# Two layer norms of a decoder block: ScalarE's root and VectorE's reciprocal in place of GpSimd's power, and a new order of the rows

## What was changed

In the first norm and in the one ahead of the cross attention, GpSimd's power is replaced by a square root on ScalarE (in place) and a reciprocal on VectorE. The first norm's roots stand behind ScalarE's four diagonal products (`diag`). In the second norm, VectorE writes the first group's normed rows ahead of the second group's statistics. An activation that asks for the root's table is put in front of the scan's last output copy, and the one that asks for the exponential's comes behind the second root. TensorE's transposes of the second group (`queries(1)`) and their copy on ScalarE move from in front of the loop into its first steps. Later norms keep GpSimd's power.

```diff
@@ gpsimd
-            pool.wait_ge(pool_own, 1)
-            for h in range(2):
-                pool.wait_ge(lnv_ready, 2 * h + 2)
-                nc.gpsimd.tensor_tensor(lnr[:, h, :, :].rearrange("p a b -> p (a b)"),
-                                        lnv[:, h, :, :].rearrange("p a b -> p (a b)"),
-                                        neg_half[:, :], ALU.pow).then_inc(lnr_ready, 1)
...
             products(NC - 1)
-            for i in range(2):
-                inverse_roots(i, i)
@@ scalar
+            def first_roots(h):
+
+                act.wait_ge(lnv_ready, 2 * h + 2)
+                nc.scalar.activation(lnv[:, h, :, :], lnv[:, h, :, :], ACT.Sqrt).then_inc(root_ready, 1)
+
+            def second_roots(g):
+
+                act.wait_ge(var_ready, g + 1)
+                nc.scalar.activation(var[:, g * GB:(g + 1) * GB], var[:, g * GB:(g + 1) * GB],
+                                     ACT.Sqrt).then_inc(root_ready, 1)
...
             for m in range(4):
                 nc.scalar.activation(diag[:, m, :], ident[:, :], ACT.Identity,
                                      scale=cols_s[:, 2 + m:3 + m]).then_inc(diag_ready, 1)
+            for h in range(2):
+                first_roots(h)
             act.wait_ge(bias_ps, 1)
...
+            nc.scalar.activation(small[:, 4:5], ones[:, 0:1], ACT.Sqrt)
             outputs_out(NC - 1)
...
             act.wait_ge(small_ready, 1)
+            second_roots(0)
+            queries_out(0)
+            second_roots(1)
             nc.scalar.activation(small[:, 5:6], small[:, 1:2], ACT.Exp)
-            queries_out(0)
-            queries_out(1)
             for s in range(STEPS):
                 if 1 <= s <= NP:
                     full_out(HALVES * (s - 1) + 1)
+                if s == 1:
+                    queries_out(1)
@@ vector
+            def reciprocals(dst, src, n, ready):
+
+                dve.wait_ge(root_ready, n)
+                nc.vector.reciprocal(dst, src).then_inc(ready, 1)
...
             for h in range(2):
+                reciprocals(lnr[:, h, :, :], lnv[:, h, :, :], h + 1, lnr_ready)
                 dve.wait_ge(lnr_ready, h + 1)
...
-                settle()
-                stats(xs, b0, b1)
                 if g == 0:
+                    settle()
+                    stats(xs, b0, b1)
                     aggregate(b0, b1)
                     variance(b0, b1)
-            normalise(qn, xs, 0, GB, 1, qn_ready)
-            aggregate(GB, B)
-            variance(GB, B)
-            normalise(qn, xs, GB, B, 2, qn_ready)
+            for g in range(NG):
+                b0, b1 = g * GB, (g + 1) * GB
+                if g:
+                    settle()
+                    stats(xs, b0, b1)
+                    aggregate(b0, b1)
+                    variance(b0, b1)
+                reciprocals(rs[:, b0:b1], var[:, b0:b1], 3 + g, rs_ready)
+                normalise(qn, xs, b0, b1, g + 1, qn_ready)
@@ tensor
             hq_project(0)
-            queries(1)
             pe.wait_ge(ctxp_ev, len(CTX_UNITS))
             for s in range(STEPS):
...
                 if s < NP:
                     positions(HALVES * s + 1)
+                if s == 0:
+                    queries(1)
```

More of the change, by code:

```diff
@@ L192, in layer @@
         rs_ready = sem("rs_ready")
+        root_ready = sem("root_ready")
         lnv_ready = sem("lnv_ready")
@@ L515, in _ @@
             nc.gpsimd.memset(ones[:, :], 1.0).then_inc(ones_ready, 1)
-            pool.wait_ge(pool_own, 1)
-            for h in range(2):
-                pool.wait_ge(lnv_ready, 2 * h + 2)
-                nc.gpsimd.tensor_tensor(lnr[:, h, :, :].rearrange("p a b -> p (a b)"),
-                                        lnv[:, h, :, :].rearrange("p a b -> p (a b)"),
-                                        neg_half[:, :], ALU.pow).then_inc(lnr_ready, 1)
             def inverse_roots(i, g):
                 pool.wait_ge(var_ready, i + 1)
+                pool.wait_ge(pool_own, 1)
                 nc.gpsimd.tensor_tensor(rs[:, g * GB:(g + 1) * GB], var[:, g * GB:(g + 1) * GB],
```

## What the kernel has to compute

```python
def _layernorm(x, axis=-1, eps=1e-05):
    m = jnp.mean(x, axis=axis, keepdims=True)
    v = jnp.var(x, axis=axis, keepdims=True)
    return (x - m) / jnp.sqrt(v + eps)
...
# attn: norms its input again, projects to q, k, v, beta, runs a delta-rule
# scan over the 128 tokens with an 8x8 state for each of 16 heads
x = x + _L0_attn_ref(_layernorm(x, axis=-1), ...)
# xattn: 16 heads, scores with relative positions, softmax, gated values
x = x + _L0_xattn_ref(_layernorm(x, axis=-1), ctx_1024, ctx_1024, mask, ...)
# ffn: 8 experts, two of them per token, and a shared one
x = x + _L0_ffn_ref(_layernorm(x, axis=-1), ...)
```

## Where the time went without the edit

| | |
|---|---|
| time, median of 3 runs | 316.87 us (316.0 to 317.38) |
| profiled execution | 318.48 us, its span 316.7 us |
| busy share of the span | PE 89%, DVE 68%, POOL 60%, ACT 56% |
| chain that ended last | PE 56%, DVE 27%, ACT 9%, POOL 3%, issue 3% |
| mean granted TensorE clock | 0.968 |

### Profiler output for the unedited kernel

One profiled execution on the slowest core, in us unless ns is written; L12 is line 12 of the kernel. 1 busy time (PEld: TensorE's weight loads), 2 busy tenths in 40 slices (PEclk: granted clock), 3 DMA queues, 4 the chain that ended last, 5 costly groups with the idle time before them and its releaser, 6 DMA issues.

```text
span 316.7 us, 7206 instructions
## 1 busy us (share of the span) xinstructions
PE 280.4 (89%) x2516; PEld 193.1 (61%) x2516; DVE 214.3 (68%) x866; ACT 176.8 (56%) x519; POOL 188.7 (60%) x207
## 2 busy tenths in 40 slices
PE   2985949899999849879999999986989999999997
PEld 0874415864456724457777777876866437944496
DVE  5479999999999475575566566985783476524311
ACT  3269624478555404389989898986572535123300
POOL 3129897996983032379788778898640199128600
PEclk9999788999999978999999999996899999999999
DMA  7920000000000353877466645574200760085001
GB/s 220 288 70 1 1 1 0 4 0 0 1 0 3 81 151 119 242 235 231 143 192 180 198 145 182 170 201 96 63 0 2 205 161 0 7 239 159 0 2 33
DMA packets 28261, 31.88 MB, mean 101 GB/s; under 512 B 5632, under 2 KB 20416, under 8 KB 28224
## 3 DMA queue, kind: packets, MB, share of 16 engines
q1 hardware_dynamic: 27936, 31.34, 33.9%
q10 hardware_dynamic: 288, 0.07, 0.1%
HBM read 20.94 MB, written 10.45 MB: 99 GB/s over the span
## 4 chain that ended last, share of the span: by engine, by line
PE 56%; DVE 27%; ACT 9%; POOL 3%; issue 3%; DMA 1%; DVEq 0%; POOLq 0%
PE ps L1646 8%; PE ps L1595 6%; PE ps L1629 6%; PE ps L1631 6%; PE ps L1543 5%; DVE ps L1085 5%; PE ps L1407 5%; DVE ps L1088 5%; PE ps L1522 5%; DVE ps L1077 4%; ACT region L876 4%; PE ps L1583 4%; DVE region L1094 4%; PE ps L1563 4%; PE ps L1469 2%
## 5 line engine op out<-in xcount | busy, mean ns | idle before, releaser
L876 ACT ACTIVATE region<-region,nmax 128x120 f32<-128x120 f32 x128 | 48.8, 385 | 6.6 <-DVE nmax L1185 6.6
L641 POOL TENSOR_TENSOR region<-region,maskadd 128x480 f32<-128x480 f32 x32 | 42.0, 1333 | 13.6 <-DMA region<-rel_rows 13.6
L1595 PE MATMUL ps<-hvo,region 120*128 120x128 f32 x256 | 34.8, 286 | 5.7 <-DVE region L1208 3.7
L1595 PEld LDWEIGHTS ps<-hvo,region 120*128 120x128 f32 x256 | 31.6, 196 | 8.4 <-DVE region L1208 4.9
L676 POOL TENSOR_TENSOR region<-region,hvo 128x512 f32<-128x512 f32 x22 | 27.4, 1269 | 15.4 <-DMA hvo<-pw_rows 13.1
L1306 DVE TENSOR_TENSOR region<-hk,ps 128x512 f32<-128x512 f32 x28 | 19.2, 685 | 24.8 <-ACT hk L888 24.8
L888 ACT ACTIVATE hk<-ps 128x512 f32<-128x512 f32 x28 | 16.7, 595 | 32.9 <-PE ps L1631 32.8
L656 POOL TENSOR_TENSOR region<-region,rden 128x480 f32<-128x480 f32 x32 | 32.0, 1000 | 2.5
L1085 DVE TENSOR_REDUCE ps<-ps 128x8 f32<-128x96 f32 x128 | 33.1, 259 | 0.0
L1088 DVE TENSOR_TENSOR ps<-region,ps 128x80 f32<-128x80 f32 x128 | 30.7, 240 | 0.4 <-POOL region L564 0.3
L1077 DVE TENSOR_TENSOR ps<-region,ps 128x80 f32<-128x80 f32 x128 | 30.2, 236 | 0.0
(11 more groups left out here) (171 smaller groups left out, 546.9 us busy)
## 6 DMA issues: line engine op xcount, KB each, us to landing
rel_rows<-region SPq DMA_DIRECT2D x32, 302.0 KB, 3.1
region<-rel_rows SPq DMA_DIRECT2D x64, 120.0 KB, 3.0
hvo<-pw_rows SPq DMA_DIRECT2D x8, 256.0 KB, 5.0
region<-in_W SPq DMA_DIRECT2D x2, 512.0 KB, 4.3
hvo<-pw_rows SPq DMA_DIRECT2D x4, 224.0 KB, 4.2
hvo<-pw_rows SPq DMA_DIRECT2D x4, 192.0 KB, 4.1
hvo<-pw_rows SPq DMA_DIRECT2D x4, 160.0 KB, 4.3
xs<-in_x SPq DMA_DIRECT2D x2, 256.0 KB, 3.6
```

Source lines behind the costliest of these rows:

```text
L641: nc.gpsimd.tensor_tensor(rel[:, m % 3, half, :, :].rearrange("p k (j b) -> p k j b", b=2), rel[:, m % 3, half, :, :].rearrange("p k (j b) ...
L876: ins = nc.scalar.activation(pbuf[:, k % 4, b, :], pbuf[:, k % 4, b, :], ACT.Exp, bias=nmax[:, c:c + 1], accum_out=rsum[:, c:c + 1])
L1595: ins = nc.tensor.matmul(ps[:, Y_BANK, bl * C:(bl + 1) * C], pT[:, k % 4, bl, :], hvo[:, g * GB + bl, q, place * C:(place + 1) * C], start ...
```

## Measured

Change in run time: +0.36%.

The changed kernel took 318.38 us (median of 20 executions, 317.01 to 319.18), the kernel before 316.99 us (20 executions, 315.95 to 318.62). The ratio, taken over all executions and not from the two medians, is 1.0036 with a 95% interval of 1.0019 to 1.0053: slower by about 1.1 us, where the medians are 1.4 us apart.

What follows compares the result with a forecast made beforehand. Both norms were taken as bound by the chain from VectorE's sums through the root to the rows TensorE transposes. -0.3 - 0.6 + 0.45 + 0.2, given as -0.3 to -0.5 us of 316.87, led to 316.4 us, between 314.8 and 317.9.

Steps and rivals of the forecast that it cites:

- The first norm: Between the load of x and the first projections: 0.3 to 0.4 us off the transposes; TensorE may lose half.
- ScalarE's bias diagonals end before the first sums do: At the first norm: ScalarE is free by then, so its two roots are hidden.
- The second norm's rows: Between the scan and the first queries: first group's rows no longer wait for second group's sums; queries' projection 0.6 us earlier.
- the price of the move: Second group's transposes among the positions, where TensorE is busy: some 0.45 us back, plus 0.1 to 0.3 us for the clock.
- hardly comes earlier: Clock's rise at the second place, with less TensorE work ahead of it: eats another 0.1 to 0.3 us.
- the strongest way to the other side: Emptier TensorE before the first positions: half clock about 3 us longer, costing some 1.5 us, 318.2 us; slower given 0.11.
- the 0.5% to which I gave 0.71: Whole kernel: time within 0.5% of before, chance 0.71; faster by over 0.5% 0.18, slower 0.11.
- my terms for the two norms: Gains at the first and second places: -0.3 and -0.6 us in the sum.
- the term set against them: Second group's transposes moved among the positions and the clock's rise: +0.45 and +0.2 us in the sum.

## Looking back

### Why the prediction was wrong

**The main cause.** The change made the kernel 0.36% slower over all executions (medians 318.38 and 316.99 us), because it moved the second group's four transposes from in front of the cross attention's loop into it. With that move alone the kernel of before took 319.27 us against 317.85 us (ratio 1.0061, 95% interval 1.0032 to 1.0090). With the changed kernel kept and the move taken back it took 317.01 us against the same 317.85 (ratio 0.9968, 0.9942 to 0.9993). The transposes had filled a wait of TensorE at the low clock. Without them TensorE was idle there for 0.93 us, and the clock stayed at 1.2 GHz for 10.2 us in the profiled execution, where it had been 6.8 us before.

**That it is mainly the clock, not the transposes' new place.** With four transposes of rows already done put into the empty place, their result unread, the changed kernel took 316.14 us (ratio 0.9960, 0.9934 to 0.9986), though TensorE had more to do and the moved transposes stayed where the change had put them. In that trace the low clock lasted 6.8 us again. Over the traces the two cases stay apart: where TensorE had transposes in that wait, its low clock lasted 6.8 us (kernel before), 6.8 us (first norm changed alone), 3.4 us (move taken back) and 6.8 us (useless transposes); where it had none, 10.2 us (changed kernel) and 10.2 us (move alone). That is one trace of each kernel. Of the other executions only the mean granted clock over the whole span is on record. It points the same way and settles nothing by itself: 0.967 or more came in 13 of the 35 executions of the kernel before, in 8 of the 12 with the useless transposes, in 4 of the 12 with the move taken back and in 4 of the 12 with the first norm changed alone, but in none of the 20 of the changed kernel and none of the 12 with the move alone. The mean counts other stretches too. The traced execution with the useless transposes has 0.957, the lowest value that occurs, since its clock was also low elsewhere (0.83 from 140 to 150 us, where the changed kernel had 1.00).

The Trainium skill says on its page "TensorE: Matmul & The Clock Gate", Part 1, that a monitor sets the clock "based on how busy the PE has been recently". This case's traces agree: 0.93 us of idleness more, and 3.4 us more at the low clock.

**The first norm: right for the rows, not shown for what follows.** I forecast 0.3 to 0.4 us off the transposes behind it, of which TensorE might lose half. The second half's rows start 0.5 us earlier against the first sums (4.49 against 4.98 us), with ScalarE's roots and VectorE's reciprocals of 0.2 us. But TensorE's projections behind the transposes start 6.28 us after the first sums in place of 6.42 us, and 6.47 us with this part changed alone; with the move taken back it was 5.93 us. I had written that ScalarE's bias diagonals end before the first sums do. They end 0.7 us behind them in the trace of before (5.69 against 5.01 us) and 1.4 us behind them after the change (6.21 against 4.80 us), and TensorE's bias products, which wait for the diagonals, then held up the transposes. In the time of the kernel this part alone gave 0.9978 (0.9953 to 1.0003), so that what it is worth at the end stays open.

**The second norm's rows: right.** I forecast 0.6 us earlier for the first projection of queries; it came 0.68 us earlier, 5.35 against 6.03 us after the first residual sum (VectorE's addition behind the scan, from which the marks around the second norm are counted).

**The step that failed: the price of the move.** I took 0.45 us for the transposes' own time at the full clock and 0.1 to 0.3 us for the clock, and wrote that its rise "hardly comes earlier". In fact it came 3.7 us later: 13.9 us after the first residual sum, where it had been 10.2 us. Measured, the move costs some 1.9 us alone (95% interval 1.0 to 2.9), and some 2.2 us within the change (1.0036 over 0.9968 is 1.0068). Between the second and the third projection of queries in the cross attention's loop 2.3 us are lost: TensorE's work there ran at half speed, the second projection in 2.08 us for 1.12, the positions behind it in 1.26 for 0.74, and the moved transposes in 1.11 us, where with the useless transposes they took 0.66 us at the full clock. I had the mechanism, and as the strongest way to the other side I even priced it at 318.2 us, near the 318.38 that came; but I took it for the unlikely case. The kernel stayed within the 0.5% to which I gave 0.71, on the other side of zero. Two things in the trace of before spoke for it. TensorE's only work between the first projection and the first positions was these transposes. And the rise of the clock at 120.94 us stood at the start of the second projection (120.91 us), so any delay of it would fall on dense work.

**The sum.** With the move taken back, the other parts gave 0.9968 (0.9942 to 0.9993), or 1.0 us (0.2 to 1.8), against some 0.9 us in my terms for the two norms. They agree with it within that wide interval; the term set against them, 0.65 us, was too small by a factor of three. As written down, -0.3 - 0.6 + 0.45 + 0.2 is -0.25 us, which gives 316.6 us and not the 316.4 us that I predicted, nor the -0.3 to -0.5 us; that slip is small beside the term.

**What stays open.** How much of the 0.5 to 0.7 us that the transposes take among the positions reaches the end: with the useless transposes (0.9960) and with the move taken back (0.9968) the times can't be told apart. The useless transposes gained some 2.4 us on the changed kernel, and the traces show 1.2 us of it, at the third projection of queries. From there to the end the six traces need between 192.6 and 194.4 us, with low clocks at different places; how much of this comes from the edits stays open.

### What to carry to other kernels

Work of TensorE that seems to cost time in a wait may be what brings its clock up. Before moving such work into a dense loop, look at the granted clock around it: at a low clock, with the rise close by, the price of the move isn't the work's own time but the dense work behind it at half speed. Where nothing useful can fill the wait, useless products can pay: in this kernel they turned 1.0036 into 0.9960.

### What was not expected of the hardware

The clock fell in the changed kernel, and in the two built on it, though TensorE's idle time ahead of the second norm's transposes had become shorter, 2.54 us in place of 3.23 us; a shorter gap did not keep it up. The moment of the fall isn't tied to the program. Counted from the first residual sum it fell after 3.42 us before; in three kernels that do the same up to there it fell after 3.70 us (changed kernel), 4.44 us (useless transposes) and 5.10 us (move taken back), and in the last the low clock lasted but 3.4 us.

The same page and part of the Trainium skill calls the number of slow products at the start "run-variable". The traces agree: the 32 products behind the first norm took 5.91 us in the profiled execution of before, 3.81 us in that of after, and 3.98 us with the move alone, whose first norm is that of before. These 2.1 us are more than the 1.4 us by which the profiled execution of after has the shorter span, and they don't come with the change. The clock of 1.00 in the rows hides this:

```profile
12.00:14.00 2.00, 2.00 (x12) 2.00 (x11) 0.69 (x1) 0.00 (x0) 0.00 (x0) 1.00 1.09 354
...
16.00:18.00 2.00, 2.00 (x21) 2.00 (x20) 1.01 (x2) 0.60 (x1) 0.00 (x0) 1.00 0.02 3
```

In the trace of before TensorE has 12 products of the same size in one stretch of 2 us and 21 in another, both at a clock of 1.00. The clock's records in that trace begin only at 15.1 us (9.6 us in that of after), and the rows count everything ahead of the first record as full clock. At the start of a kernel the pace of the products has to be read, and not the clock column; the mean clock doesn't count this start either.
